# Cross-attention with the latent keys in front, turned once per batch, and the combined output weights made in pairs

## The chip, the cores and the metric

The kernel is one program on 1 core of a Trainium2 chip. The metric is the device time of one execution in microseconds (us); lower is better. The kernel before took 360.32 us, the median of 3 runs (358.68 to 360.5).

## What is computed

Three sublayers, each with a residual: cross-attention of 8 batches of 32 latents to 512 context rows and to themselves, latent attention over 256 tokens, and a linear layer.

```python
# x (8, 32, 512), ctx (8, 512, 512); H, KV, HD = 16, 4, 96
hidden = concatenate([context, latents], axis=1)          # 544 keys of each batch
q = latents @ Wq.T; k = hidden @ Wk.T; v = hidden @ Wv.T  # 16 query heads share 4 key heads
attn = softmax(q @ k.T / sqrt(96)); x = x + (attn @ v) @ Wo.T
# latent attention, 32 heads, causal; q_lora 192, kv_lora 64, nope 128, rope 64, v 128
q = rms_norm(x @ wq_a.T) @ wq_b.T; kv_up = rms_norm(kv_c) @ wkv_b.T
x = x + softmax(q_nope @ k_nope.T + q_pe @ k_pe.T) @ v @ wo.T
x = x + layernorm(x) @ weight.T + bias
```

The order of the keys inside a softmax does not matter, as long as scores and values use the same order.

## The kernel before, in words

Every engine has its own instruction list, written out by hand, and the engines wait for each other by semaphores. Products that need full precision are made of three matmuls on a high and a low part of each operand (`three`, L1182).

**Head.** TensorE (PE) runs `WARM` = 7 matmuls on zeros (L1238), then the first batch's keys (`first_keys`, L1219 to L1224), values, and the latents' keys, queries and values (`NPRO` units). The latents' keys leave through `klst` and six DMAs of the queue of SyncE (SP) to `klat` (L370); ScalarE (ACT) waits for their landing (`s_klat`) before it sends its own query DMAs (L639) and goes on copying units out.

**Cross-attention.** Per batch b and key head g (8 x 4 steps) a step is: scores of one key head for 4 query heads x 32 latents = 128 rows and 544 keys into two PSUM banks of 272 columns each (`scores`); the largest value on VectorE (DVE, L926); exponentials on ACT into `pr` (L651); division by the sum on DVE (L932, L933); PE turns `pr` by four transposes of 128 x 128 for the context keys (L1328, PSUM bank `B_TURN`) and a fifth of 128 x 32 for the latent keys (L1329, a free corner of a score bank, `latents_turned`); ACT copies the four out as `pt` (L677), DVE the fifth into rows 0 to 31 of `pt4` (L960), whose other rows are zero; PE multiplies with the values, four matmuls (L1308) and a fifth for the latents (L1310), into 128 columns of bank `B_OUT` (`attended`); DVE places the result in `outT`, one copy of 96 x 96 and three of 32 x 32 (`o_out`, L910, L913), and counts `s_placed`. PE waits for `s_placed` before it writes `B_OUT` again. Between these, PE projects keys and values of the following batches, or in the last two batches multiplies with the output weights (`wox`). Latent keys and values of a batch come by SP's DMAs (`latent_keys` into columns 512 to 543 of `kt`, `latent_values` into rows 0 to 31 of the fifth value block, L363). `each_batch` runs batches 1 to 4 in a loop of two rounds, the others are written out.

**Latent attention, first part.** PE multiplies the two query weights (`absorb_raw`, L1380), turns the products (`absorb`, L1388, L1389), makes the latents (`latents`, L1398) and turns the normalised latents (`turn_queries`). There are four such products m; m = 0 and 2 use two banks, m = 1 and 3 two others, so `absorb_raw(3)` waits until DVE has read m = 1 completely: `pe.wait_ge(s_absorbed_low, 4)`. DVE reads each m in two steps, `absorbed_low_first` (L1010) and `absorbed_low_rest` (L1017), between the norms of token halves t = 0 and 1 (`rms`, L1023 to L1038):

```python
                if t == 0:
                    absorbed_low(0)
                    absorbed_low_first(1)
                else:
                    absorbed_low_rest(1)
```

**Latent attention, second part.** `combine(p)` (L1475) multiplies value and output weights of a pair of heads into one bank, ACT and DVE split it into high and low (`combined_high` L761, `combined_low` L1104), and `product` (L1182, tiles `wc`, `och`, `ocl`) uses it, three matmuls for each pair of heads and token half. `weighted` (L1491) is probabilities times latents. The order on PE around the change is the list `combine(8)`, `product(0, 0, 0, 4)`, `combine(9)`, `product(0, 0, 4, 6)` and so on to `combine(15)`. Banks follow from p (`cbank`), and `combine(p)` waits until DVE has read the one before in its bank.

Of the kernel before, what the change touches and what calls it, by code (L numbers as in the profile page):

```python
# [15 lines left out]
ALU = mybir.AluOpType  # L16
# [31 lines left out]
WARM = 7  # L48
# [49 lines left out]
def build(nc, A, out):  # L98
    with ExitStack() as ctx:
# [29 lines left out]
        small = sb("small", [P, 208])  # L129
# [8 lines left out]
        (wq,), (kt1, v1, qc1, vlst), (wah, wal, was, mraw1, mraw2), (wo3, wf16, wf), (wc3,) = overlay(  # L138
# [3 lines left out]
             ("vlst", [P, TT, KVD], F32)],  # L142
# [38 lines left out]
        (klat, kst, pr, pt, pt4), (wrs, woxh2, wa01), (wrs_, qpe), (wrs__, ocl) = overlay(  # L181
            "r_misc", 25216,
            [("klat", [HD, 2, KV, TOK], F32R), ("kst", [P, 2, NK, CTX], F32R),
             ("pr", [P, KEYS], F32), ("pt", [P, 512], F32), ("pt4", [P, P], F32)],
# [56 lines left out]
        s_scores, s_negmax, s_exps, s_probs, s_turned, s_probsT, s_probsT_lat, s_attended, s_placed = (  # L241
            sem(n) for n in ("s_scores", "s_negmax", "s_exps", "s_probs", "s_turned", "s_probsT", "s_probsT_lat",
                             "s_attended", "s_placed"))
# [36 lines left out]
        mx, nm, rs, ri = (small[:, 32 + 4 * i:36 + 4 * i] for i in range(4))  # L280
        ssq = small[:, 48:52]
        vb, sdb, rrb, ntb = (small[:, 192 + 4 * i:196 + 4 * i] for i in range(4))
        mmx = [small[:, 64 + 16 * w:80 + 16 * w] for w in range(4)]
        msum = [small[:, 128 + 16 * w:144 + 16 * w] for w in range(4)]
# [36 lines left out]
        def latents_turned(g):  # L321

            return ps[0:S, sbank(g) + 1, HALF:HALF + P]
# [9 lines left out]
        def _(sp):  # L333
# [13 lines left out]
            def keys(b, par):  # L347

                for j in range(NK):
                    sp.wait_ge(s_k_out, NK * b + j + 1)  # L350
                    for r, g, at, n in blocks_of(j):
                        sp.dma_start(bits(kt[par][at:at + n, :, g, 0:CTX]),
                                     bits(kst[r:r + n, :, j, :])).then_inc(s_keys, 16)

            def latent_keys(b, par):

                for half in range(2):
                    sp.dma_start(bits(kt[par][:, half, :, CTX:KEYS]),
                                 bits(klat[:, half, :, bass.ds(S * b, S)])).then_inc(s_latent_keys[par], 16)
# [21 lines left out]
            sp.wait_ge(s_zeroed, 4)  # L381
# [16 lines left out]
            def follow(b, par):  # L398
# [41 lines left out]
            sp.wait_ge(s_attended, KV * (B - 1))  # L440
# [25 lines left out]
        def _(pool):  # L466
# [10 lines left out]
            pool.memset(pt4[:], 0.0).then_inc(s_zeroed, 1)  # L477
# [78 lines left out]
        def _(act):  # L556
# [91 lines left out]
            def exps(n, g):  # L648

                act.wait_ge(s_negmax, n + 1)  # L650
                act.activation(pr[:].rearrange("p (a k) -> p a k", a=2), ps[:, sbank(g):sbank(g) + 2, 0:HALF], ACT.Exp,  # L651
# [153 lines left out]
        def _(dve):  # L805
# [100 lines left out]
            def o_out(b, g):  # L906

                dve.wait_ge(s_attended, KV * b + g + 1)
                o, c = ps[:, B_OUT, 0:P], bass.ds(S * b, S)
                dve.tensor_copy(outT[0:HD, OG * g:OG * g + OG, c],  # L910
                                o[0:HD, 0:OG * S].rearrange("p (h s) -> p h s", h=OG)).then_inc(s_placed, 1)
                for i in range(OG):
                    dve.tensor_copy(outT[HD:P, OG * g + i, c], o[32 * i:32 * i + 32, OG * S:P]).then_inc(s_placed, 1)  # L913

            def o_split(g):

                dve.wait_ge(s_placed, OPIECES * (KV * (B - 1) + g + 1))
# [11 lines left out]
            def scaled(n, g):  # L929
# [3 lines left out]
                dve.tensor_scalar(pr[:], pr[:], ri[:, g:g + 1], None, ALU.mult).then_inc(s_probs, 1)  # L933
# [49 lines left out]
            dve.wait_ge(s_zeroed, 4)  # L983
# [657 lines left out]
```

## Time and profile before

| what | value |
|---|---|
| time of the profiled execution | 359.88 us |
| its span, first to last instruction | 358.1 us |
| around the span | 1.8 us |
| median of 3 runs | 360.32 us |
| PE busy | 347.0 us, 97% |
| DVE busy | 206.8 us, 58% |
| ACT busy | 130.7 us, 36% |
| POOL (GpSimd) busy | 93.2 us, 26% |
| share of PE in the chain that ended last | 88% |

The span is what the trace covers; changes are worked out against it. A busy share is an average over stages; which engine a stage waits for is read from the chain of waits and from the stage's own rows. A matmul's busy time in the trace is longer than its step, because matmuls overlap; steps are read from the chain.

### The profile page before, as it was taken

To read this page: it belongs to the slowest core of one execution; us is meant where nothing else is said; L and a number is where in the kernel's file an instruction comes from. 1 tells how busy PE (TensorE), PEld (TensorE's weight loads), DVE (VectorE), ACT (ScalarE), POOL (GpSimd) and SP (SyncE) were. 2 spreads that over 40 slices of the span, in tenths; PEclk is the share of its full clock that TensorE was granted. 3 is DMA by queue.
4 is the path that set the end of the run, shared out by engine and by line. 5 is a ranking of instruction groups with operands and counts; after the bars stand their busy time and mean duration, and the time that the engine had idled before them with its cause. 6 is when DMAs were issued, how large, how long until landed. Compare 5 with 4: busy or idle time off the path is not lost.

```text
span 358.1 us, 6421 instructions
## 1 busy us (share of the span) xinstructions
PE 347.0 (97%) x2370; PEld 302.6 (85%) x2370; DVE 206.8 (58%) x525; ACT 130.7 (36%) x272; POOL 93.2 (26%) x80
## 2 busy tenths in 40 slices
PE   8999899999999999999999999999997999999995
PEld 6899898999999999999999999989875986644583
DVE  3863554455544635545446456355866676985646
ACT  3432223452433324224233346453325433453500
POOL 1454710280230330420410538570000000412000
PEclk9999999999999999999999999999999999999999
DMA  7999435926655244244253474998959300420001
GB/s 246 380 275 225 108 111 170 248 82 192 237 169 154 64 110 137 64 131 114 64 155 92 124 255 118 291 403 326 236 219 392 146 2 2 178 117 2 0 0 59
DMA packets 29337, 57.24 MB, mean 160 GB/s; under 512 B 9601, under 2 KB 13313, under 8 KB 28033
## 3 DMA queue, kind: packets, MB, share of 16 engines
q1 hardware_dynamic: 26768, 54.67, 49.5%
q10 hardware_dynamic: 2544, 2.25, 2.2%
q8 instruction: 16, 0.26, 0.3%
q14 instruction: 9, 0.07, 0.1%
HBM read 37.11 MB, written 4.06 MB: 115 GB/s over the span
## 4 chain that ended last, share of the span: by engine, by line
PE 88%; DVE 6%; DMA 2%; ACT 1%; SPq 1%; issue 1%; ACTq 0%; POOL 0%; DVEq 0%; POOLq 0%
PE ps L1182 58%; PE ps L1308 8%; PE ps L1328 4%; PE ps L1475 4%; PE ps L1310 2%; DMA klat<-klst 2%; PE ps L1238 2%; PE ps L1453 2%; PE ps L1398 1%; PE ps L1380 1%; PE ps L1437 1%; PE ps L1438 1%; SPq L370 1%; PE ps L1329 1%; PE ps L1232 1%
## 5 line engine op out<-in xcount | busy, mean ns | idle before, releaser
L470 POOL TENSOR_TENSOR hl<-raw,hh 128x512 fp32r<-128x512 f32 x24 | 31.7, 1341 | 110.9 <-DVE hh L837 110.9
L651 ACT ACTIVATE pr<-ps,small 128x544 f32<-128x544 f32 x32 | 22.8, 714 | 87.6 <-DVE small L926 81.1
L926 DVE TENSOR_REDUCE small<-ps 128x1 f32<-128x544 f32 x32 | 23.2, 724 | 47.2 <-PE ps L1182 47.2
L1182 PE MATMUL ps<-wvh,hh 128*128 128x384 f32 x128 | 44.6, 348 | 0.4 <-DVE kst L849 0.2
L1182 PE MATMUL ps<-wvl,hh 128*128 128x384 f32 x128 | 43.0, 336 | 0.0
L1182 PE MATMUL ps<-wvh,hl 128*128 128x384 f32 x128 | 42.9, 335 | 0.0
L1182 PE MATMUL ps<-hh,wkh 128*128 128x512 f32 x84 | 33.9, 404 | 0.3 <-DVE hl L893 0.3
L1308 PE MATMUL ps<-pt,v 128*96 128x128 f32 x256 | 33.2, 273 | 0.0
L1182 PE MATMUL ps<-hl,wkh 128*128 128x512 f32 x84 | 32.8, 390 | 0.0
L1182 PE MATMUL ps<-hh,wkl 128*128 128x512 f32 x84 | 32.8, 390 | 0.0
L1308 PEld LDWEIGHTS ps<-pt,v 128*96 128x96 f32 x256 | 29.7, 163 | 0.5
L1182 PE MATMUL ps<-kt,qc 96*128 96x272 f32 x192 | 29.3, 288 | 0.0
L1182 PEld LDWEIGHTS ps<-kt,qc 96*128 96x128 f32 x192 | 27.8, 188 | 1.4
L1182 PEld LDWEIGHTS ps<-wvh,hh 128*128 128x128 f32 x128 | 24.1, 188 | 1.4 <-DVE kst L849 0.9
L932 DVE RECIPROCAL small<-small 128x1 f32<-128x1 f32 x32 | 5.2, 164 | 33.5 <-ACT pr L651 33.5
L1182 PEld LDWEIGHTS ps<-wvh,hl 128*128 128x128 f32 x128 | 24.1, 188 | 0.0
L1182 PEld LDWEIGHTS ps<-wvl,hh 128*128 128x128 f32 x128 | 24.0, 188 | 0.0
L539 POOL TENSOR_TENSOR pm<-pm,small 128x512 f32<-128x512 f32 x4 | 4.2, 1050 | 74.0 <-DVE small L1088 74.0
L849 DVE TENSOR_TENSOR kst<-ps,kst 128x512 fp32r<-128x512 f32 x24 | 16.3, 688 | 12.2 <-ACT kst L646 10.8
L1182 PE MATMUL ps<-wc,och 128*128 128x512 f32 x64 | 22.0, 405 | 0.5 <-DVE ocl L1111 0.5
L612 ACT COPY v<-ps 128x384 f32<-128x384 f32 x32 | 15.1, 474 | 19.3 <-PE ps L1182 19.1
L677 ACT COPY pt<-ps 128x512 f32<-128x512 f32 x32 | 19.0, 594 | 4.0 <-PE ps L1310 3.6
(204 smaller groups left out, 786.7 us busy)
## 6 DMA issues: line engine op xcount, KB each, us to landing
wo<-in_wob SPq DMA_DIRECT2D x4, 2048.0 KB, 8.0
raw<-in_ctxT SPq DMA_DIRECT2D x28, 256.0 KB, 4.4
kt<-kst SPq DMA_DIRECT2D x16, 384.0 KB, 4.0
kt<-kst SPq DMA_DIRECT2D x16, 256.0 KB, 3.7
wq<-in_wqT SPq DMA_DIRECT2D x3, 1024.0 KB, 14.5
woxr<-in_woxT SPq DMA_DIRECT2D x3, 1024.0 KB, 8.0
wqb<-in_wqbn SPq DMA_DIRECT2D x1, 3072.0 KB, 12.0
kt<-kst SPq DMA_DIRECT2D x16, 128.0 KB, 3.9
```

Of the source, the lines that this page charges most:

```text
L470: pool.tensor_tensor(hl[par][:, k, :], raw[:, k, :], hh[par][:, k, :], ALU.subtract).then_inc(s_ctx_low, 1)
L612: act.copy(vv[par][:, i, :], ps[:, vbank(b, par, i), 0:KVD]).then_inc(s_v_out, 1)
L651: act.activation(pr[:].rearrange("p (a k) -> p a k", a=2), ps[:, sbank(g):sbank(g) + 2, 0:HALF], ACT.Exp, bias=nm[:, g:g + 1], accum_out=r ...
L677: act.copy(pt[:], ps[:, B_TURN, :]).then_inc(s_probsT, 1)
L849: dve.tensor_tensor(kst[:, 1, j, :], ps[:, kbank(b, par, j), :], kst[:, 0, j, :], ALU.subtract).then_inc(s_k_out, 1)
L926: dve.tensor_reduce(nm[:, g:g + 1], ps[:, sbank(g):sbank(g) + 2, 0:HALF], AX.XY, ALU.max, negate=True).then_inc(s_negmax, 1)
L1182: mm = pe.matmul(o, w, m, start=first and i == 0, stop=last and i == 2)
L1238: pe.matmul(ps[:, B_LAT, 0:TOK], kpT[:, 0, 0:P], kpT[:, 0, :], start=True, stop=True)
L1308: pe.matmul(o, vv[par][:, j, HD * g:HD * g + HD], pt[:, P * j:P * j + P], start=(j == 0), stop=False)
L1310: pe.matmul(o, vv[par][:, NV, HD * g:HD * g + HD], pt4[:], start=False, stop=True).then_inc(s_attended, 1)
L1328: pe.transpose(ps[:, B_TURN, P * j:P * j + P], pr[:, P * j:P * j + P], ident[:])
L1475: mm = pe.matmul(ps[KL * odd:KL * odd + KL, cbank(p), :], wvn[:, h, :], wo[h // 8][:, h % 8, :], start=True, stop=True)
```

## The change

Latent keys take columns 0 to 31 of the scores and of `kt`, context keys columns 32 to 543. `pr` is 640 columns wide, and key head g's 544 columns begin at 32 g (`probs`), so the next head overwrites a head's context columns and leaves its latent columns; after the fourth head columns 0 to 127 hold the latent columns of all four. In batches 0 to 6 PE turns them by one transpose of 128 x 128 at g = 3, DVE makes one copy `pt4` of 128 x 128, and the latent rows of the values lie block by block: key head g's 32 rows by 96 columns at partitions 32 g, the rest of the block zero, which takes four DMAs instead of one (`latent_values`). The four results of a batch share bank `B_OUT`, 128 columns each. The four latent matmuls of a batch (`attended_lats`) run together at the beginning of the next batch, counted by a semaphore of their own (`s_attended_lat`), and `o_out` places all four heads by one copy of 96 x 384 and three of 32 x 128. In the last batch every head is turned, multiplied and placed by itself as before, the latent transpose now being 128 x 128. `WARM` is 5. The clearing of `pt4` is gone. In the first part of latent attention DVE reads m = 1 completely before the norm of t = 1. In the second part combines 9 and 10, 11 and 12, 13 and 14 are neighbours on PE, and products come in blocks of four pairs.

```diff
-WARM = 7
+WARM = 5
...
-             ("pr", [P, KEYS], F32), ("pt", [P, 512], F32), ("pt4", [P, P], F32)],
+             ("pr", [P, KEYS + S * (KV - 1)], F32), ("pt", [P, 512], F32)],
...
-            return ps[0:S, sbank(g) + 1, HALF:HALF + P]
+            return ps[:, sbank(g) + 1, HALF:HALF + P]
+
+        def probs(g, first, last):
+
+            return pr[:, S * g + first:S * g + last]
...
-                sp.dma_start(vv[par][0:S, NV, :], vlat[bass.ds(S * b, S), :]).then_inc(s_latent_values[par], 16)
+                for g in range(KV):
+                    c = slice(HD * g, HD * g + HD)
+                    sp.dma_start(vv[par][S * g:S * g + S, NV, c], vlat[bass.ds(S * b, S), c]
+                                 ).then_inc(s_latent_values[par], 16)
...
                     if not first:
-                        sp.wait_ge(s_attended, KV * b)
+                        sp.wait_ge(s_attended_lat, b)
                     latent_values(b + 1, 1 - par)
...
-            def o_out(b, g):
-
-                dve.wait_ge(s_attended, KV * b + g + 1)
-                o, c = ps[:, B_OUT, 0:P], bass.ds(S * b, S)
-                dve.tensor_copy(outT[0:HD, OG * g:OG * g + OG, c],
-                                o[0:HD, 0:OG * S].rearrange("p (h s) -> p h s", h=OG)).then_inc(s_placed, 1)
+            def o_out(b, first, last):
+
+                n, c = last - first, bass.ds(S * b, S)
+                o = ps[:, B_OUT, P * first:P * last].rearrange("p (g h s) -> p g h s", g=n, s=S)
+                to = outT[:, OG * first:OG * last, c].rearrange("p (g h) s -> p g h s", g=n)
+                dve.tensor_copy(to[0:HD], o[0:HD, :, 0:OG]).then_inc(s_placed, 1)
                 for i in range(OG):
-                    dve.tensor_copy(outT[HD:P, OG * g + i, c], o[32 * i:32 * i + 32, OG * S:P]).then_inc(s_placed, 1)
+                    dve.tensor_copy(to[HD:P, :, i], o[32 * i:32 * i + 32, :, OG]).then_inc(s_placed, 1)
...
-                    dve.wait_ge(s_turned, n + 1)
-                    if not (first and g == 0):
-                        dve.wait_ge(s_attended, n)
-                    dve.tensor_copy(pt4[0:S, :], latents_turned(g)).then_inc(s_probsT_lat, 1)
-
-                    if g >= 1:
-                        o_out(b, g - 1)
-                    elif not first:
-                        o_out(b - 1, KV - 1)
+                    if last or g == KV - 1:
+                        dve.wait_ge(s_turned, n + 1)
+                        if last and g > 0:
+                            dve.wait_ge(s_attended, n)
+                        elif not first:
+                            dve.wait_ge(s_attended_lat, b)
+                        dve.tensor_copy(pt4[:], latents_turned(g)).then_inc(s_probsT_lat, 1)
+
+                    if g == 0 and not first:
+                        dve.wait_ge(s_attended_lat, b)
+                        o_out(b - 1, 0, KV)
...
                 if t == 0:
                     absorbed_low(0)
-                    absorbed_low_first(1)
-                else:
-                    absorbed_low_rest(1)
+                    absorbed_low(1)
...
-                if not (is_first(b) and g < 2):
-                    pe.wait_ge(s_probsT_lat, KV * b + g - 1)
+                if left(b) == 0 and g >= 2:
+                    pe.wait_ge(s_probsT_lat, B + g - 2)
+                elif g == 1 and not is_first(b):
+                    pe.wait_ge(s_probsT_lat, b)
...
+            def attended_lats(b, par):
+
+                pe.wait_ge(s_probsT_lat, b + 1)
+                pe.wait_ge(s_latent_values[par], 32 * (b + 2 - par))
+                for g in range(KV):
+                    mm = attended_lat(par, g)
+                mm.then_inc(s_attended_lat, 1)
...
-                    pe.transpose(latents_turned(g), pr[:, CTX:KEYS], ident[:]).then_inc(s_turned, 1)
+                    if left(b) == 0 or g == KV - 1:
+                        tr = pe.transpose(latents_turned(g), pr[:, 0:P], ident[:])
+                    tr.then_inc(s_turned, 1)
                     if g > 0:
                         attended(b, par, g - 1)
                     elif not is_first(b):
                         attended(b - 1, 1 - par, KV - 1)
+                        attended_lats(b - 1, 1 - par)
...
             product(0, 0, 0, 4)
             combine(9)
-            product(0, 0, 4, 6)
             combine(10)
-            product(0, 0, 6, HP)
+            product(0, 0, 4, HP)
             combine(11)
-            product(0, 1, 0, 3)
             combine(12)
+            product(0, 1, 0, 4)
             weighted(1)
-            product(0, 1, 3, 6)
             combine(13)
-            product(0, 1, 6, HP)
             combine(14)
+            product(0, 1, 4, HP)
             combine(15)
```

How the order moves, first on PE in the last two batches, where the end of one batch meets the next; `kt,qc` are scores, `ident,pr` the transposes, `pt,v` the value matmuls, `woxh,oh` the output weights. Before, beginning with the last scores ahead of batch 7:

```order
L1182 MATMUL ps<-kt,qc 128x272 x6
L1328 MATMUL ps<-ident,pr 128x128 x4
L1329 MATMUL ps<-ident,pr 32x128
L1308 MATMUL ps<-pt,v 96x128 x4
L1310 MATMUL ps<-pt,v 96x128
L1182 MATMUL ps<-woxh,oh 128x512
L1182 MATMUL ps<-woxh,ol 128x512
```

And with the change:

```order
L1192 MATMUL ps<-kt,qc 128x272 x6
L1357 MATMUL ps<-ident,pr 128x128 x4
L1359 MATMUL ps<-ident,pr 128x128
L1319 MATMUL ps<-pt,v 96x128 x4
L1331 MATMUL ps<-pt,v 96x128 x4
L1192 MATMUL ps<-woxh,oh 128x512
L1192 MATMUL ps<-woxh,ol 128x512
```

The latent matmuls of batch 6 stand together (L1331 x4, where one L1310 stood at each step); in the steps g = 0, 1 and 2 of batches 0 to 6 the row of the fifth transpose is gone.

Second on DVE in the first part of latent attention, from the second of t = 0's scaled latents (`ql`) on. Before:

```order
L1038 SCALAR_TENSOR_TENSOR ql<-ps,small,qnw 128x128
L1010 TENSOR_TENSOR wal<-ps,wah 128x512
L1017 TENSOR_TENSOR was<-ps,was 64x512
L1010 TENSOR_TENSOR wal<-ps,wah 128x512
L1023 TENSOR_SCALAR small<-small 128x1
L1025 TENSOR_SCALAR small<-small 128x1
```

And with the change:

```order
L1050 SCALAR_TENSOR_TENSOR ql<-ps,small,qnw 128x128
L1022 TENSOR_TENSOR wal<-ps,wah 128x512
L1029 TENSOR_TENSOR was<-ps,was 64x512
L1022 TENSOR_TENSOR wal<-ps,wah 128x512
L1029 TENSOR_TENSOR was<-ps,was 64x512
L1035 TENSOR_SCALAR small<-small 128x1
L1037 TENSOR_SCALAR small<-small 128x1
```

The second `was` row, which `absorb_raw(3)` waits for, stood nine rows further down, behind the whole norm of t = 1 and its two `ql` rows, and now stands in front of them.

Third on PE in the second part, from `combine(9)` on. Before, `combine(9)`, two pairs, `combine(10)`:

```order
L1475 MATMUL ps<-wo,wvn 64x512 x2
L1182 MATMUL ps<-wc,och 128x512
L1182 MATMUL ps<-wc,ocl 128x512
L1182 MATMUL ps<-wc,och 128x512 x2
L1182 MATMUL ps<-wc,ocl 128x512
L1182 MATMUL ps<-wc,och 128x512
L1475 MATMUL ps<-wo,wvn 64x512 x2
```

And with the change, `combine(9)` and `combine(10)` in one row, four pairs, then the next two combines:

```order
L1507 MATMUL ps<-wo,wvn 64x512 x4
L1192 MATMUL ps<-wc,och 128x512
L1192 MATMUL ps<-wc,ocl 128x512
L1192 MATMUL ps<-wc,och 128x512 x2
L1192 MATMUL ps<-wc,ocl 128x512
L1192 MATMUL ps<-wc,och 128x512 x2
L1192 MATMUL ps<-wc,ocl 128x512
L1192 MATMUL ps<-wc,och 128x512 x2
L1192 MATMUL ps<-wc,ocl 128x512
L1192 MATMUL ps<-wc,och 128x512
L1507 MATMUL ps<-wo,wvn 64x512 x4
```

PE changes between the two kinds of matmul less often; the number of matmuls is the same.

## Rows read from the trace of the kernel before

**Rows 1.** The page: granted TensorE clock in tenths, 40 slices.

```profile
PEclk9999999999999999999999999999999999999999
```

**Rows 2.** Waits of PE over the span: total us, times, longest us.

```profile
PE ps L1380 <- DVE was L1017: 2.2, 1, 2.2
...
PE ps L1182 <- ACT qst L632: 1.2, 1, 1.2
```

**Rows 3.** The chain in time order, one step of batch 4: start us, us, what.

```profile
160.35 0.44 PE ps L1328 x4
160.79 0.11 PE ps L1329
160.90 0.87 PE ps L1308 x8
161.77 0.22 PE ps L1310 x2
161.99 4.87 PE ps L1182 x24
```

**Rows 4.** Groups of instructions on DVE by form: busy us, mean ns; idle before.

```profile
L913 DVE COPY outT<-ps 32x32 f32<-32x32 f32 x48 | 9.0, 187 | 1.5
L960 DVE COPY pt<-ps 32x128 f32<-32x128 f32 x32 | 8.7, 271 | 0.0
```

**Rows 5.** Waits of SP's queue, batches 1 to 2 (95 to 125 us).

```profile
SPq L358 <- PE ps L1182: 3.3, 1, 3.3
```

**Rows 6.** SP's DMA issues in order of time, batch 0: start us, us for the issues.

```profile
68.92 0.43 SPq L363 DMA_DIRECT2D v<-vlat_scratch  x1
...
76.82 3.12 SPq L345 DMA_DIRECT2D raw<-in_ctxT  x4
```

**Rows 7.** Instructions of DVE in order of time, first part of latent attention.

```profile
274.23 0.15 DVE L1023 TENSOR_SCALAR small<-small 128x1 f32<-128x1 f32 x1
...
276.10 0.34 DVE L1038 SCALAR_TENSOR_TENSOR ql<-ps,small,qnw 128x128 f32<-128x128 f32 x1
276.48 0.68 DVE L1017 TENSOR_TENSOR was<-ps,was 64x512 fp32r<-64x512 f32 x1
```

**Rows 8.** Instructions of PE in order of time, the same stage.

```profile
273.48 1.52 PE L1380 MATMUL ps<-wqb,wkn 128*64 128x192 f32 x16
277.21 1.52 PE L1380 MATMUL ps<-wqb,wkn 128*64 128x192 f32 x16 [2.22 <-DVE was L1017]
281.24 0.36 PE L1182 MATMUL ps<-qlah,wrh 128*128 128x256 f32 x1 [0.17 <-issue]
```

**Rows 9.** The chain in time order, second part of latent attention.

```profile
317.17 3.01 PE ps L1182 x12
320.18 1.01 PE ps L1475 x4
321.19 1.59 PE ps L1182 x6
...
335.59 1.87 PE ps L1475 x8
```

**Rows 10.** Warm-up line L1238 (ns min/median/max, first, last start); DVE in time order.

```profile
L1238 PEld LDWEIGHTS ps<-kpT x14: 191/337/337, 1.5 to 6.7; 128*128 128x128 f32 x14
...
5.28 0.56 DVE L855 TENSOR_TENSOR wkl<-wst,wkh 128x384 fp32r<-128x384 f32 x1
```

**Rows 11.** The chain in time order, head.

```profile
1.53 5.75 PE ps L1238 x14
7.28 0.23 PE ps L1219
...
31.89 6.00 DMA klat<-klst
```

**Rows 12.** Stretches: length, busy of each engine, PEclk, DMA share, GB/s.

```profile
32.00:34.00 2.00, 2.00 (x19) 2.00 (x19) 0.65 (x1) 0.39 (x1) 1.64 (x2) 1.00 1.15 213
36.00:37.00 1.00, 1.00 (x11) 1.00 (x10) 0.69 (x1) 0.00 (x0) 0.64 (x2) 1.00 0.10 33
```

More of the change, by code:

```diff
@@ L137, in build @@
             [("qsn", [P, NPAIR, TOK], F32), ("ptm", [P, 4, 512], F32)])
-        (wq,), (kt1, v1, qc1, vlst), (wah, wal, was, mraw1, mraw2), (wo3, wf16, wf), (wc3,) = overlay(
+        (wq,), (kt1, v1, qc1, vlst, pt4), (wah, wal, was, mraw1, mraw2), (wo3, wf16, wf), (wc3,) = overlay(
             "r_wq", 32768,
@@ L238, in build @@
         s_q_high, s_q_low = sem("s_q_high"), sem("s_q_low")
-        s_scores, s_negmax, s_exps, s_probs, s_turned, s_probsT, s_probsT_lat, s_attended, s_placed = (
+        s_scores, s_negmax, s_exps, s_probs, s_turned, s_probsT, s_probsT_lat, s_attended, s_attended_lat, s_placed = (
             sem(n) for n in ("s_scores", "s_negmax", "s_exps", "s_probs", "s_turned", "s_probsT", "s_probsT_lat",
-                             "s_attended", "s_placed"))
+                             "s_attended", "s_attended_lat", "s_placed"))
         s_wox_high, s_wox_low = sem("s_wox_high"), sem("s_wox_low")
@@ L279, in build @@
         va, sd, rr, nt = (small[:, 16 + 4 * i:20 + 4 * i] for i in range(4))
[L280 to L284, printed above, removed]
+        nm, rs, ri = (small[:, 32 + 4 * i:36 + 4 * i] for i in range(3))
+        ssq = small[:, 44:48]
+        vb, sdb, rrb, ntb = (small[:, 188 + 4 * i:192 + 4 * i] for i in range(4))
+        mmx = [small[:, 60 + 16 * w:76 + 16 * w] for w in range(4)]
+        msum = [small[:, 124 + 16 * w:140 + 16 * w] for w in range(4)]
         block = ctx.enter_context(nc.Block())
@@ L439, in _ @@
             sp.dma_start(wkn[:], A["wkn"]).then_inc(s_wqb, 16)
-            sp.wait_ge(s_attended, KV * (B - 1))
+            sp.wait_ge(s_attended_lat, B - 1)
             sp.wait_ge(s_rope_saved, 96)
@@ L1296, in attended, with attended_lat @@
             def attended(b, par, g):
-                n = KV * b + g
+                n, last = KV * b + g, left(b) == 0
+                pe.wait_ge(s_probsT, n + 1)
                 if g == 0:
                     pe.wait_ge(s_v_out, NV * (b + 1))
-                    pe.wait_ge(s_latent_values[par], 8 * (b + 2 - par))
-                pe.wait_ge(s_probsT, n + 1)
-                pe.wait_ge(s_probsT_lat, n + 1)
-                if not (is_first(b) and g == 0):
-                    pe.wait_ge(s_placed, OPIECES * n)
-                o = ps[0:HD, B_OUT, 0:P]
-                for j in range(NV):
-                    pe.matmul(o, vv[par][:, j, HD * g:HD * g + HD], pt[:, P * j:P * j + P],
-                              start=(j == 0), stop=False)
-                pe.matmul(o, vv[par][:, NV, HD * g:HD * g + HD], pt4[:], start=False, stop=True
-                          ).then_inc(s_attended, 1)
+                    if not is_first(b):
+                        pe.wait_ge(s_placed, OPIECES * b)
+                elif last:
+                    pe.wait_ge(s_placed, OPIECES * (b + g))
+                for j in range(NV):
+                    mm = pe.matmul(ps[0:HD, B_OUT, P * g:P * g + P], vv[par][:, j, HD * g:HD * g + HD],
+                                   pt[:, P * j:P * j + P], start=(j == 0 and (last or g == 0)), stop=False,
+                                   skip_group_check=True)
+                if last:
+                    pe.wait_ge(s_probsT_lat, B + g)
+                    if g == 0:
+                        pe.wait_ge(s_latent_values[par], 32 * (b + 2 - par))
+                    mm = attended_lat(par, g)
+                mm.then_inc(s_attended, 1)
+            def attended_lat(par, g):
+                return pe.matmul(ps[0:HD, B_OUT, P * g:P * g + P], vv[par][:, NV, HD * g:HD * g + HD], pt4[:],
+                                 start=False, stop=True, skip_group_check=True)
+            def attended_lats(b, par):
+                pe.wait_ge(s_probsT_lat, b + 1)
+                pe.wait_ge(s_latent_values[par], 32 * (b + 2 - par))
+                for g in range(KV):
+                    mm = attended_lat(par, g)
+                mm.then_inc(s_attended_lat, 1)
             project(1, 1, 0, KC)
@@ L1372, in absorb_raw @@
                 elif m == 1:
-                    pe.wait_ge(s_placed, OPIECES * KV * B)
+                    pe.wait_ge(s_placed, OPIECES * (B - 1 + KV))
                 else:
```

30 lines of the change are left out of this document (16 added, 14 removed).

## The prediction

> **What bounds the kernel now.** The page comes first: PE is busy in nearly the whole span, at the full granted clock in all forty slices [rows 1]. Then the waits of PE: the longest is 2.2 us, one place, and the second that matters here is 1.2 us in the head [rows 2]. So a change is worth what it takes from PE's own steps, or from one of these few waits. What a step costs is read from the chain, not from the busy time of a matmul. One step of cross-attention is four transposes of 0.44, the latent transpose of 0.11, eight records of value matmuls of 0.87, two latent records of 0.22, and 4.87 of projections and scores, 6.51 us in all without a wait [rows 3]. The thirty other steps are alike up to the last batches, where they are shorter. DVE, ACT, POOL and SP run beside it with idle time in each step.
>
> **The sum** is made against the profiled execution: 358.1 us of span and 1.8 around it, 359.88, which is 0.44 below the median of 360.32. Gains in the span are taken off the median. A measurement of this kernel can tell about 0.5%, 1.8 us, from no change.
>
> **Cross-attention, PE.** Before there are 32 latent transposes, with the change 7 (one in each of batches 0 to 6) and 4 in the last batch: 21 fewer. Each takes 0.11 on the chain [rows 3], and nothing waits in its place, since before and after it PE's own work follows at once: 21 x 0.11 = 2.3 us. The wider one (128 x 128 for 128 x 32) is priced by the four of 128 x 128 in the same rows, 0.44 / 4 = 0.11, the same. The latent value matmuls stay 32 and only move. Bounds: 2.3 at most; 0 at least, if DVE or ACT were what PE really kept pace with.
>
> **Cross-attention, the others.** DVE loses three `pt4` copies of 0.27 and twelve of its sixteen placing copies of a batch [rows 4]; that was idle time beside PE, worth nothing to the end. The new copies are not in the trace. Three of 32 x 128 are like L960's form, 0.27 each; the one of 96 x 384 lies between 0.27 and the 0.69 of a row of 512 elements such as L1017 [rows 4, 7]. They make 1.1 to 1.5 us in one piece at the start of a batch. The new wait on `s_attended_lat` stands before it; behind it on DVE are two `hh` casts and the next maximum, which can begin only when the scores at the end of the step are there. PE wants `s_placed` at g = 1, one step of 6.5 us later, and the shared bank therefore costs nothing. PE's own new wait at the batch's start, on `pt4`, is met by a copy that DVE made a step earlier. If the cover were gone it would be 1.5 us for each of seven batches.
>
> **SP.** Each batch issues three more DMAs for the latent values, 0.43 each [rows 6], 1.3 us. They stand ahead of the next latent keys and context in SP's queue, and before those SP waits for the last scores anyway, 3.3 us where the wait is shortest [rows 5]. So they are covered. The values are needed only at the batch's end. In the head the same three stand ahead of the context of batch 2, which is cast only in batch 0's own steps.
>
> **Latent attention, first part.** Here is the 2.2 us wait. `absorb_raw(2)` runs from 273.48 for 1.52 and ends at 275.0; `absorb_raw(3)` starts at 277.21, behind DVE's L1017 of m = 1 [rows 8]. DVE does that step at 276.48, after the norm of t = 1, which it begins at 274.23 [rows 7]. With the change L1017 runs first: 274.2 + 0.7 = 274.9, so PE goes on at 275.0. The norm of t = 1 then begins 0.7 later, and its end, 276.10 + 0.34 = 276.44, becomes 277.1. PE has `absorb_raw(3)` until 276.5 and two transposes, and waits for this norm until 277.15 where it began the same transposes at about 278.9. The new wait is 0.35 long and in the place of the old one. After them come sixteen more transposes of 0.11 and 0.17 of issue [rows 3, 8], so the queries begin near 277.15 + 0.2 + 1.8 + 0.2 = 279.3 in place of 281.24: gain 1.9. What comes late next is the split of the turned latents on ACT and DVE, which has those 1.8 us of transposes as its cover in both orders. Bounds: 2.2, the whole wait, and 0, if a wait for ACT, which also takes its root 0.7 later, ate it all.
>
> **Second part.** From 317.17 to 337.46 PE does sixteen pairs in six blocks and seven combines in six places [rows 9]. Two pairs in a block take 1.59 and four 3.01, so a block is 0.17 to 0.2 plus 0.7 for each pair; a combine alone takes 1.01, two together 1.87, so a pair saves 0.15. With the change there are four blocks and four places: 2 x 0.2 + 2 x 0.15 = 0.7, and `weighted(1)` now follows matmuls of the other kind, which takes 0.1 back: 0.6. The neighbours' waits are met: `combine(10)` needs the split of 7, which DVE finishes before the first block ends, and `combine(12)` the split of 10, which has a block and a combine, 3.9 us, for one cast of ACT and one subtraction of DVE of about 0.7 each. Bounds 0 and 0.8.
>
> **Warm-up.** Fourteen records take 5.75 us up to 7.28 [rows 11]; two matmuls fewer are four records, 1.6 us. The first keys' last operand is there at 5.28 + 0.56 = 5.84 [rows 10], so PE begins them 1.3 earlier, a few of them slowly, and the first chain is some 1.0 ahead. That lead runs into the landing of `klat`. Its last DMA is issued at 31.89 and takes 6.00 [rows 11]. The 16 DMA engines are full until 34 (share 1.15), then drain: 0.10 at 36 to 37, hardly more than one engine of sixteen (0.06) still at work [rows 12]. An engine with a backlog ends when it ends, whenever its last piece was queued, and PE already waits 1.2 us there for ACT [rows 2]. I take 0 for the warm-up, with 1.0 as the upper bound, and 1.0 the other way if slow matmuls ate the lead.
>
> Of the clock the trace shows this: the page grants full speed throughout [rows 1], yet the warm-up's weight loads take 337 ns until the last ones, which take 191 [rows 10]; the array ran at its lower level, 1.2 GHz, until shortly before the last load at 6.7, with PE busy all the way. With the change ten records end at 1.53 + 4.1 = 5.6, and PE idles 0.2 to 0.3 us before that point. The Trainium skill, TensorE: Matmul & The Clock Gate, section "What's actually happening", says that the low clock is the default and that activity releases it. By that rule the gap could put the release off; that this case would lose by it no row here shows. As a mechanism of this kernel: the 36 matmuls of the first keys take 0.23 each at full speed [rows 11] and at the ratio 337 to 191 some 0.4, 0.17 more each, so a release that comes after half of them costs 3 us in the head, less the lead of 1.0 and what the `klat` wait hides: up to 2 us at the end.
>
> **Sum:** 2.3 + 1.9 + 0.6 + 0 = 4.8. The profiled execution would take 355.1, the median 355.5 us, 1.3% faster.
>
> **Rivals.**
> (1) The lead of the warm-up gets through, because the `klat` DMAs land earlier when issued earlier. For it: issue and landing are both on the chain. Against it: the full engines. 355.5 - 1.0 = 354.5.
> (2) The wait for L1017 is replaced by one as long, for ACT's root or the turned latents: 355.5 + 1.9 = 357.4. For it: DVE, ACT and PE hand over nine times in this stretch, with each step a few tenths.
> (3) The clock's release is put off: 355.5 + 2 = 357.5.
> (4) The change doesn't do what it says on the chain: PE's step is set by the others, and the transposes' 2.3 is lost: 357.8. Against it: no step of the batches is among PE's long waits [rows 2].
> (5) Slower: SP becomes late. Four issues of 0.43 are covered; but issues in a crowded moment take 0.78 (3.12 / 4 [rows 6]) and more. It decides once three extra issues pass the 3.3 us that SP waits, 1.1 each; then latent keys and context are late and PE waits in each batch. At 2 us each, four issues for the one of 0.43 are 7.6 more, 4.3 past the cover, in six batches 26 us; at 1.5 each 5.6 more, 2.3 past it, 14 us: 355.5 + 14 = 369. The speed of the issues in these rows speaks against it.
>
> **Chances.** Forecast 0.60, (1) 0.17, (2) 0.11, (3) 0.05, (4) 0.04, (5) 0.03. The range takes in the forecast, (1), (2) and most of what single runs scatter: 353.7 to 357.5. Faster by over 0.5% (below 358.5) hold all but (5) and a little of (2) to (4): 0.94; within 0.5%: 0.04; slower 0.02.
>
> **What would show it.** In the profile of the changed kernel: the chain's steps in batches 0 to 6 with g below 3 lack the 0.11 row and are 6.4 us long, with eight latent records, 0.87, at a batch's start. PE's 2.2 us wait is gone, with one near 0.35 for `ql` instead. The product stretch is near 19.7 us for 20.3. The first keys begin near 5.9, while the step after the `klat` landing begins at about 39.6 as before and PE's wait there is near 2 us. PE waits of over 0.2 us inside the batches, or `klat` landing a full 1 us earlier, would make it wrong.

## The result, and the profile after

The changed kernel took 355.82 us, the median of 11 runs (355.39 to 359.01), beside 359.79 for the kernel before (11 runs, 358.68 to 360.5): ratio 0.9901, 95% interval 0.9882 to 0.9919, faster by 3.6 to 4.0 us. The forecast was 355.5, for a gain of 4.8. The profiled execution took 356.59 us with a span of 354.8, for 358.1 before: 3.3 shorter. The page of the changed kernel:

```profile
span 354.8 us, 6191 instructions
...
PE 343.3 (97%) x2345; PEld 299.6 (84%) x2345; DVE 191.4 (54%) x420; ACT 129.7 (37%) x272; POOL 93.2 (26%) x79
...
PEclk9999999999999999999999999999999999999999
```

DVE lost 15.4 us of busy time (206.8 before) that shows in no lead of the table below; PE lost 3.7. Its longest waits (compare [rows 2]):

```profile
PE ps L1192 <- ACT qst L638: 1.6, 1, 1.6
PE ps L1248 <- POOL kpT L483: 1.5, 1, 1.5
PE ps L1523 <- issue: 1.4, 1, 1.4
PE ps L1229 <- ACT hh L567: 0.9, 1, 0.9
...
PE ps L1437 <- DVE ql L1050: 0.4, 1, 0.4
```

The 2.2 us wait for L1017 is gone and 0.4 stands in its place, as forecast. The row that nobody forecast is the third: 1.4 us in which PE waits for "issue", that is, for nothing that the instruction records show. Where the gain went is read by comparing the start of the same piece in both chains of waits:

| piece | before | after | lead | gained in between |
|---|---|---|---|---|
| first keys (L1219, now L1229) | 7.28 | 6.26 | 1.02 | head 1.0 |
| first projection after the head | 52.87 | 52.57 | 0.30 | klat landing −0.7 |
| start of `absorb_raw` (its L1380, now L1412) | 264.09 | 261.68 | 2.41 | cross-attention 2.11 |
| first queries | 281.24 | 276.92 | 4.32 | norm and L1017 1.91 |
| `weighted(0)` (L1491, now L1523) | 312.85 | 308.52 | 4.33 | 0.0 |
| first products | 317.17 | 314.58 | 2.59 | **−1.74** |
| last products | 337.46 | 334.18 | 3.28 | combines in pairs 0.69 |

Three of the four terms of the sum are there nearly to the tenth. 1.74 us went in one place. The chain of waits there, in order of time (start us, us, what):

```profile
307.51 1.01 PE ps L1507 x4
308.52 1.04 PE ps L1523 x31
309.56 1.40 issue
310.96 0.44 PE ps L1523
...
311.42 0.59 ACT och L773
...
312.04 2.50 DVE ocl L1121 x4
...
314.58 3.03 PE ps L1192 x12
317.61 1.87 PE ps L1507 x8
319.47 2.99 PE ps L1192 x12
```

`weighted(0)` is 16 matmuls in plain f32, and the trace has two records for each such matmul, 32 in all. In the kernel before they follow each other in 1.13 us. Here 31 of them run and PE stops for 1.40 before the last, without a semaphore; everything behind, ACT's `och` first, is later by that and a little more, 1.74, since the last record then takes 0.44. Further down the same rows are as forecast: combines in twos, 1.87, then four pairs, 3.0.

A step of cross-attention (batch 4) in the chain, to be laid beside [rows 3]:

```profile
158.39 0.44 PE ps L1357 x4
158.82 0.11 PE ps L1359
158.93 0.87 PE ps L1319 x8
159.81 4.87 PE ps L1192 x24
164.67 0.44 PE ps L1357 x4
165.11 0.87 PE ps L1319 x8
165.99 0.87 PE ps L1331 x8
166.86 4.94 PE ps L1192 x30
```

The fifth transpose, 0.11, stands at one step of the batch, and the latent value matmuls stand together as 0.87. PE waits for nothing between them.

### The profile page after: what moved, and what is told of

The parts are those of the page before. It is cut to its first block, busy times and chain, and to the rows that moved or that the text cites. A ratio compares the mean times of both kernels' runs of the same rounds, so it can differ in the third digit from the quotient of the medians.

```text
span 354.8 us, 6191 instructions
## 1 busy us (share of the span) xinstructions
PE 343.3 (97%) x2345; PEld 299.6 (84%) x2345; DVE 191.4 (54%) x420; ACT 129.7 (37%) x272; POOL 93.2 (26%) x79
## 4 chain that ended last, share of the span: by engine, by line
PE 86%; DVE 7%; DMA 3%; ACT 2%; issue 1%; SPq 0%; ACTq 0%; DVEq 0%
PE ps L1192 59%; PE ps L1319 8%; PE ps L1357 4%; PE ps L1507 4%; PE ps L1331 2%; DMA klat<-klst 2%; PE ps L1485 2%; DMA raw<-in_ctxT 1%; PE ps L1469 1%; PE ps L1470 1%; PE ps L1229 1%; DVE hl L899 1%; PE ps L1412 1%; PE ps L1230 1%; DVE kst L855 1%
## 5 line engine op out<-in xcount | busy, mean ns | idle before, releaser
L855 DVE TENSOR_TENSOR kst<-ps,kst 128x512 fp32r<-128x512 f32 x24 | 16.3, 688 | 19.4 <-ACT kst L652 18.9
```

The lines of the kernel that those rows point to most:

```text
L855: dve.tensor_tensor(kst[:, 1, j, :], ps[:, kbank(b, par, j), :], kst[:, 0, j, :], ALU.subtract).then_inc(s_k_out, 1)
```

## The suspect, and what the trace says of it

PE's instructions are brought by DMA packets while it runs. The page's table of queues has a queue for this, "q8 instruction", with 16 packets of 16 KB in the span. That it is PE's is a reading: PE has 4690 of the page's 6191 instructions (2345 matmuls, 2345 weight loads), and the only other instruction queue, q14, moved 0.07 MB for q8's 0.26; the experiments below bear it out. Of the stretch from the issue of the last 2 MB output weight load (`wo3`, now L465) on, the DMA view of the changed kernel, cut at 308.50, shows the load alone:

```profile
q1 hardware_dynamic: 88, 1.44, 84.1%
...
wo<-in_wob SPq DMA_DIRECT2D x1, 2048.0 KB, 8.5
```

And from 308.50 to 309.50 the instruction packet among the load's:

```profile
q1 hardware_dynamic: 22, 0.36, 89.2%
q8 instruction: 1, 0.02, 5.5%
```

In the kernel before, the view of 303.00 to 308.12, that is up to the issue of the same load:

```profile
DMA packets 1, 0.02 MB, mean 3 GB/s; under 512 B 0, under 2 KB 0, under 8 KB 0
## 3 DMA queue, kind: packets, MB, share of 16 engines
q8 instruction: 1, 0.02, 1.5%
```

There the packet runs alone, five us ahead of the load; with the change it runs in the load's middle. **Theory F** (fetch): the change took matmuls out in front (21 transposes, two warm-up matmuls), so the edge of PE's instruction block falls at a later place of the program, while SP issues `wo3` at the same place (308.12 and 303.78, both at the start of a combine). The fetch of the next block then stands behind the load, and PE runs dry one record before the end of `weighted(0)`. The rivals: **S**, a wait that the new order of the products makes; **A**, that the attention gain can't reach the end, because `och` on ACT sets the second part; **W**, the shorter warm-up.

The Trainium skill, Runtime: NRT & Kernel Launch, section "Instruction fetch mechanics", says that an engine's sequencer fetches blocks of 16 KiB, 256 instructions, through its own DMA queue while it executes, and that crossing a block's edge is "mostly hidden". The size of the packets agrees. That it is hidden holds for the kernel before; in the changed one the same crossing shows as 1.40.

## The experiments

Twelve kernels ran. The ratio behind each time is to the kernel before on the same chip (360.05 of 19 runs, 359.41 of 7, 359.98 of 17 for the three groups: e1 to e4; e5 and e7 to e9; e6 and e10 to e12). One correction to the expectations ahead of all: where one of them gives a time for an instruction fetch (304.76, 306.16 and the like) it was read from the start of the record and not of the span, which is 11.2 us later, and it belongs to an earlier packet. The table in the section after next has the right ones.

**e1**, the changed kernel again, without an edit.

> The changed kernel once more. It took 355.82 us (median) for 359.79 before, and its profiled execution (span 354.8) has a pause of 1.40 us of PE in weighted(0), before the last of its 32 records, with no releaser. Theory A, the pause is late instruction fetch at this place of PE's program and comes in every execution: it stands here again at the same record, 1 to 2 us long. Theory B, a chance of that execution: it is absent here, and the span is 353.1 to 353.5.

355.48 us (355.12 to 357.55, 5 runs), ratio 0.9865 [0.9848, 0.9881]. The pause is there again, behind the 31st matmul, 1.21 long. It belongs to the kernel, not to one execution. The ratios say something else too: the same kernel gave 0.9901 [0.9882, 0.9919] above and 0.9865 here, 0.0036 or 1.3 us apart, with intervals that don't meet. A difference of that size between two runs is not shown by time alone, and most of what follows is therefore read from the chains of waits.

**e2**, the changed kernel with the old order of combines and products.

```diff
+            product(0, 0, 4, 6)
             combine(10)
-            product(0, 0, 4, HP)
+            product(0, 0, 6, HP)
...
```

> The changed kernel with the old order of combines and products. Step 'second part' of the prediction: the product stretch, 19.60 us in the changed kernel's chain, is 20.3 again, so 0.6 to 0.7 slower than the changed kernel. Rival: the order is worth nothing at the end, time the same as the changed kernel within 0.2. If the pause in weighted(0) comes from the place in PE's instruction list it is still there, since the number of instructions ahead of it is the same.

357.06 us (355.25 to 359.47, 10 runs), 0.9919 [0.9897, 0.9942]: 1.2 to 1.6 slower than the changed kernel by medians; its interval meets that of the first measurement of the changed kernel and not that of e1. From the first products at 315.37 to the last at 335.59 it takes 20.22 us, for 19.60 in the changed kernel: the 0.6 of this part is gone again. The pause stays, 1.48 at 309.04, behind the same 31 records. S falls.

**e3**, the kernel before with the attention part alone (`WARM` 7, old norm, old products).

> The kernel before with the cross-attention part alone (WARM 7, old norm order, old products). Prediction: 21 transposes of 0.11 less, 2.1 to 2.3 us faster than before, 0.994. Rival 4: nothing. By the changed kernel's chain the stretch from the first V projection of batch 1 to the turn is 2.12 shorter. If it also gets a pause in weighted(0) the time is only 0.4 to 0.9 faster.

359.93 us (358.0 to 361.94, 10 runs), 0.9994 [0.9972, 1.0017]: no gain at all. Yet its chain reaches `absorb_raw` at 261.94, 2.15 ahead of before. Its chain of waits further on:

```profile
309.71 1.01 PE ps L1509 x4
310.72 1.03 PE ps L1525 x27
311.75 1.50 issue
313.24 0.67 PE ps L1525 x5
...
313.94 0.59 ACT och L773
```

`och` begins at 313.94, before at 314.01: all of the 2.1 was lost between. The stop lies after 27 records and no longer after 31. This kernel has two warm-up matmuls more, four records, and the stop is four records earlier. That is what an edge counted in PE instructions would do, and no semaphore stands there.

**e4**, the kernel before with the norm's order alone.

```diff
-                    absorbed_low_first(1)
-                else:
-                    absorbed_low_rest(1)
+                    absorbed_low(1)
```

> The kernel before with the earlier absorbed_low(1) alone. Prediction: PE's 2.2 us wait for L1017 goes, one of 0.35 for the second ql takes its place, 1.9 us faster, 0.995. Rival 2: a wait as long takes its place, no gain.

357.93 us (356.61 to 359.92, 4 runs), 0.9925 [0.9902, 0.9947]: 2.1 to 2.7 faster, the 1.9 of the sum and a little of scatter. The wait left is 0.4 for `ql`. There is no pause; no PE instruction was taken out.

**e5**, the changed kernel with `WARM` 7.

> The changed kernel with WARM 7. Forecast of the prediction: the lead of the shorter warm-up is lost at the landing of klat, so the time equals the changed kernel's within 0.3 us, klat lands at the same 37.6 to 38.2. Rival 1: 1.0 slower. Theory F also says that the pause moves 4 records towards the start of weighted(0), from behind record 31 to behind record 27, and stays.

355.9 us (355.68 to 356.97, 4 runs), 0.9898 [0.9882, 0.9915]: the changed kernel's time. The first projection starts at 52.76 for 52.57, `klat`'s last DMA takes 31.55 to 37.6 in place of 31.67 to 37.63. The pause is 1.32, behind 27 records. W falls: with the old warm-up the pause is there too. That the warm-up's edit is worth nothing, as forecast, is what these two executions show; the landing scatters more than their difference (see e7).

**e8**, the changed kernel with `wo3`, and `wf16` behind it, issued one scores stage later. The same DMAs, the same PE program.

```diff
             sp.wait_ge(s_queries, 2 * NQUAD)
+            sp.wait_ge(s_mla_scores, 2)
             sp.dma_start(wo3[:], A["wob"][:, 24:32, :]).then_inc(s_wo[3], 16)
```

> The changed kernel; SP waits for latent_scores(1) before it loads the last output weights wo3 and wf16, some 4 us later. Theory F: PE's pause in weighted(0) is the fetch of a block of its instructions, which starts when PE reaches latent_scores(1) and sits behind that 2 MB load (the fetch starts at 304.8, the load is issued at 303.8; in the kernel before the fetch comes at 306.2 and the load at 308.1, and there is no pause). Then the pause (1.2 to 1.5, with 0.3 of a later first record) is gone and the time is 1.7 us below the changed kernel. Rival G: the block is late in itself, whatever the load: pause as before. Rival H: wo3 comes too late for combine(12), a PE wait there of over 0.5 us.

355.09 us (353.14 to 356.57, 4 runs), 0.9892 [0.9863, 0.992]. The 1.7 us less that were expected aren't in the median, and the times, 3.4 us apart, don't tell. The chain of waits does:

```profile
305.81 1.01 PE ps L1508 x4
306.82 1.13 PE ps L1524 x32
...
307.98 0.59 ACT och L774
```

The 32 records run through, and no combine waits for its weights. The pause went with nothing changed but the time of loads that PE doesn't need there: F stands, and A falls, since `och` starts as soon as PE is done. This execution, 353.14, was also fast for another reason, in the head, which the edit doesn't touch: see e7.

**e9**, the changed kernel with 24 matmuls of one column in the head, under PE's wait for `klat`, as padding; the load stays.

```diff
+                if m == 8:
+                    for _ in range(24):
+                        pe.matmul(ps[0:1, bank, 0:1], kpT[:, 0, 0:1], kpT[:, 0, 0:1], start=True, stop=True)
```

> The changed kernel with 24 matmuls of one column more on PE ahead of unit 8 of the head (about 96 instructions, 0 to 1 us of time in a place where PE waits for ACT anyway). Theory F: the block's edge and the start of its fetch move 96 instructions back in the program, the fetch starts at 299 to 301, ahead of the load of wo3, and the pause in weighted(0) is gone without another in its place: 1.7 us less, plus 0 to 1 for the extra matmuls. Rival G: the pause moves back to latent_scores(1) with its full size.

354.77 us (354.63 to 355.08, 4 runs), 0.987 [0.9854, 0.9887], no pause. More instructions, 48 matmul records that take 1.27 us, and the time lies between the two measurements of the changed kernel. The fetch, at 297.48, runs well ahead of the load, whose first packet is at 304.65 as before the edit (304.74). So it is not the load in flight by itself that stops PE.

**e7**, the changed kernel with batch 1's context load issued behind the `klat` DMAs and not in front of them.

```diff
             keys(0, 0)
-            context(1)
...
+            context(1)
             sp.wait_ge(s_klat, 16 * 6)
             latent_keys(0, 0)
```

> The changed kernel with the load of batch 1's context (1 MB) issued behind the six klat DMAs instead of ahead of them. If klat lands late because the DMA engines have a backlog, it lands 2 to 2.6 us earlier, PE's wait for ACT's qst in the head goes and the chain is up to 1.5 us shorter, unless the context then is late for DVE (hh of batch 1, at 48). If klat's landing is set by its own issue and latency, it lands at 37.6 as before.

354.7 us (354.47 to 354.95, 4 runs), 0.9868 [0.9851, 0.9884]. PE's 1.6 us wait in the head is gone and the first projection starts at 50.89, 1.7 earlier. The DMA engines are no longer full while `klat` goes out: stretches of e7 (length, busy time of each engine, granted clock, DMA share, GB/s), where the changed kernel has a share of 0.99, 1.08 and 1.11 in the same ones:

```profile
28.00:30.00 2.00, 2.00 (x20) 2.00 (x18) 0.65 (x2) 0.69 (x2) 0.00 (x0) 1.00 0.59 174
30.00:32.00 2.00, 2.00 (x19) 2.00 (x18) 0.62 (x2) 0.39 (x1) 0.70 (x1) 1.00 0.63 151
32.00:34.00 2.00, 2.00 (x19) 2.00 (x18) 1.00 (x2) 0.39 (x1) 1.64 (x2) 1.00 0.64 190
```

ACT goes on at 34.01 and not at 37.63. The pause is still there, 1.04 at 307.95.

One execution of each kernel can't show what this is worth, since the head scatters. SP goes on behind the landing of `klat` at 34.07 here and at 33.83 and 34.78 in e10 and e12, which have the same edit; in the eleven profiled executions without it that is between 35.84 and 38.33. The 35.84 is e8's: there PE doesn't wait for `qst` either, and the first projection starts at 50.80, as early as in e7. The earlier landing is shown by three against eleven. By its ratio e7 is ahead of the first measurement of the changed kernel, 0.9901, and level with the second, 0.9865, so its 1.7 us are not shown by time.

**e12**, e7 with `WARM` 7.

> The changed kernel with the context load after the klat DMAs and seven warm-up matmuls in place of five. With the landing of klat freed from the load's backlog, a head lead can get through or not. If the landing still sets the step behind it, as now with five, the project step begins again near 50.9 and the time is that of the edit with five, 354.7 us. If the lead of two warm-up matmuls is worth its 0.8 us once the landing follows its issue, the step begins near 51.7 and the time is 355.5.

355.0 us (353.25 to 355.98, 6 runs), 0.9862 [0.9841, 0.9884]. The first projection starts at 51.98, 1.09 later than in e7: once `klat` doesn't stand behind the load, the two warm-up matmuls are worth 1.1. The second expectation had the start. The time lies between the two expected ones. In the profiled execution the pause is missing, which I had not expected: its fetch began 1.9 ahead of the load's first packet (table below), which gives back the 1.04 that e7 loses. Whether the other five had it is not known; they lie between 353.25 and 355.98.

**e11**, e3 with e8's edit: the attention part alone, `wo3` later.

> The kernel before with only the attention part of the change (latent keys in front, one turn for each batch), and wo3 issued one scores stage later. The attention part alone was 2.15 us ahead at the end of cross-attention and gave no gain in the end. If the instruction fetch behind the wo3 load took those 2.1 us, this one has no pause behind 300 us and keeps them: 2 us faster than the kernel before, near 357.7. If the 2.1 us are lost for another reason in the second part of latent attention (och on ACT), the time stays within 0.5 us of the kernel before.

358.23 us (358.15 to 358.63, 4 runs), 0.9957 [0.9942, 0.9972], where e3 had 0.9994 [0.9972, 1.0017]. From the first projection (53.30, in this execution 0.43 later than before) to `absorb_raw` (262.41) it is 209.11 for 211.22: 2.11 less, and with the pause gone its first products start at 315.49 for 317.17. The attention part is worth 2.1, and in e3 the fetch took it: its `weighted(0)` takes 3.20 us (1.03, 1.50 and 0.67) for 1.13. The two times agree with this, with intervals that just touch.

**e6**, the kernel before with the new order of combines and products alone.

> The kernel before with only the new order of combines and products in the second part of latent attention. The sum of the forecast gives 0.6 us for it, between 0 and 0.8: 4 blocks of products for 6 and 4 places of combines for 6. The changed kernel with the old order was 1.2 slower by medians, with an interval that holds 0.6. The stretch of products and combines should be near 19.6 us for 20.3, and no pause stands ahead of it, since everything in front is as before and the fetch runs ahead of the load. Expected 0.5 to 0.8 faster, ratio 0.998; a ratio above 1.0005 would speak against the term, one under 0.996 says that it hides something else.

359.67 us (356.95 to 360.87, 12 runs), 0.9994 [0.9975, 1.0014]. The time can't tell 0.6 from nothing. The chain can: from the first products at 316.70 to the last at 336.29 it takes 19.59, before 20.29, so 0.70, without a pause. The same 0.69 as in the changed kernel.

**e10**, the changed kernel with the edits of e7 and e8 together.

> The changed kernel with the two edits that gained alone put together: the context load of batch 1 is issued after the latents' key DMAs in the head, and the 2 MB load of the last output weights (wo3) is issued one scores stage later. If PE's instruction fetch waits behind wo3 and the landing of klat behind the context load, the two gains lie in different stages and add: the pause of 1.0 to 1.5 us after the x31 combines is gone and the step behind the klat landing begins near 50.9. From about 354.7 of the context edit alone less 1.0 to 1.7: 353.0 to 353.7 us, 1.8% faster than the kernel before. If the second gain was only scatter of the head, 354.7. If the pause turns up elsewhere, at least 354.7 with a piece named issue of over 1 us on the chain behind 300 us.

353.35 us (352.89 to 354.48, 5 runs), 0.9823 [0.9806, 0.984]: 6.4 us faster than the kernel before, and faster than either edit alone. Its interval lies below that of e7 (0.9851 to 0.9884), and by these times the pause costs 1.3 to 1.6 us, little more than the 1.3 by which two measurements of one kernel differed. The chains agree: the first products start 1.54 earlier than in e7, of which 0.15 comes from the head. Its interval also lies below both of the changed kernel's, so the two edits together are shown by time. The chain of waits of e10:

```profile
50.74 10.01 PE ps L1193 x48
...
306.76 1.13 PE ps L1524 x32
...
311.07 3.02 PE ps L1193 x12
...
330.67 9.08 PE ps L1193 x39
```

Beside before: 52.87, 312.85, 317.17 and 337.46, so leads of 2.1, 6.1, 6.1 and 6.8. The gains of all the parts reach the end.

## All fourteen executions side by side

The start of the instruction packet in question and of the load's first packet, from the trace's DMA records in each profiled execution (us of the span); the last column is the piece "issue" in `weighted(0)`:

| kernel | fetch | load's first packet | fetch minus load | pause |
|---|---|---|---|---|
| before | 303.13 | 309.06 | −5.9 | none |
| e4 norm alone | 302.99 | 309.10 | −6.1 | none |
| e6 products alone | 302.70 | 308.60 | −5.9 | none |
| e9 padded | 297.48 | 304.65 | −7.2 | none |
| e11 attention, load later | 307.82 | 311.28 | −3.5 | none |
| e10 both | 303.51 | 306.86 | −3.4 | none |
| e8 load later | 304.12 | 306.93 | −2.8 | none |
| e12 context later, `WARM` 7 | 302.32 | 304.20 | −1.9 | none |
| e7 context later | 306.70 | 303.13 | +3.6 | 1.04 |
| e1 | 309.63 | 305.87 | +3.8 | 1.21 |
| after | 308.54 | 304.74 | +3.8 | 1.40 |
| e3 attention alone | 310.76 | 306.93 | +3.8 | 1.50 |
| e2 old products | 308.10 | 304.21 | +3.9 | 1.48 |
| e5 `WARM` 7 | 308.86 | 304.95 | +3.9 | 1.32 |

Nothing lies between −1.9 and +3.6. In the six with a pause the fetch, 0.89 us long, starts 3.6 to 3.9 us behind the load's first packet, and PE goes on 1.4 to 1.6 us behind the fetch's end. Shown is that the pause comes and goes with this order, both when the load is moved (e8, e10, e11) and when the edge is (e9). Not shown is when the fetch is asked for: e5 and e12 have the same PE program, and only one of them has the pause, so near the edge it may fall either way. In e8, e10, e11 and e12 the fetch starts between 0.9 us before and 2.1 us after the start of the combine that stands ahead of the 96 score records, and the load's first packet comes 1.0 after that start in the changed kernel, in the middle of this range. In the kernel before the fetch is 5.0 ahead of that combine, in e9 6.2.

## Why the prediction was right and where it was wrong

The forecast, 355.5, was 0.3 off the median, and the mechanisms are those of the sum. That it came so near is in part luck: the gain was forecast as 4.8, and was 4.0 by the medians and 3.3 in the profiled executions; the kernel before had a median of 359.79 in this comparison and not the 360.32 from which the forecast was taken off, and the head gave 0.3 that the sum had at 0. One loss was not in the sum, and it matters more than the 0.3.

- **Cross-attention**, 2.3: measured 2.11 (after) and 2.11 (e11), 21 transposes of 0.10. "Nothing waits in its place" held up to `absorb_raw`.
- **First part**, 1.9: 1.91, with the new wait of 0.35 drawn at 0.35. e4 has it alone.
- **Second part**, 0.6: 0.69 and 0.70.
- **Warm-up**, 0: the lead at the first keys was 1.02 (the operand that set it was the cast of the first context piece, ACT at 5.52 for 0.63, and not DVE's L855), at the projection 0.30. The reason given, engines with a backlog end when they end, fits e7 and e12, where the landing came earlier once the load stood behind it. Rival 1 did not come in this pair: `klat` landed 0.3 earlier, not 1.0. Its landing scatters by more than that, though (37.4 to 38.3 in five more executions with seven warm-up matmuls and the load in front, 35.8 to 38.2 in four more with five), so a gain of some tenths isn't excluded.
- **Rival 2** and **rival 4** did not come; nor did **rival 5**: SP's 32 issues for the latent values took 0.42 each at the median and 1.69 at most, and PE waits for none of them. **Rival 3**: the granted clock is full in all slices, and of the first keys' matmul records the first takes 0.47 and the next ones 0.23, the full-speed step of [rows 11].
- **The step that failed** is the sum itself, "2.3 + 1.9 + 0.6 + 0". It priced instructions that go, and took for granted that PE's instructions are there when it wants them. Removing 25 matmul records (x2370 to x2345 on the page) and as many weight loads moved the edge of a fetched block against a 2 MB load: −1.74, the largest miss among the terms, and negative where its lower bounds said 0. The profile before had what was needed to see the risk: q8's packets in the table of queues and the load 5 us behind one of them. Without this loss the profiled gain would have been 5.0, for a forecast of 4.8.

The range, 353.7 to 357.5, held the result since it was wide enough for a loss of a rival's size; none of the rivals was this one.

## What to carry to other kernels

When PE stops for "issue" in the middle of a run of equal matmuls, look at the instruction queue's packets and at what large load is in flight; adding or removing any instruction far ahead can bring or remove such a stop, so judge a part of a change by its own stretch of the chain and not by the total. A large load that nobody needs soon should be issued behind small transfers that somebody waits for (e7) and outside the stretches in which an engine runs through many short instructions (e8); the two together gave 1.5 to 2.8 us more than the change alone, by the ratios of e10 and of the two measurements of the changed kernel. Where PE waits for a landing, look at the landing first: work taken from in front of it was worth 0.2 us at the step behind it while the landing was late (e5 and the changed kernel), and 1.1 when it was early (e7 and e12). And measure the same kernel twice: here its two ratios were further apart than their intervals.

## What the runs showed of the hardware that was not expected

The fetch behind a load, above: e3 lost 2.1 us of gain with it. And PE's clock falls after such stops in some executions. In the profile of e4 PE waits 1.9 us for `klat` (`qst`), and the stretches after it read (length, busy times, granted clock, DMA share, GB/s):

```profile
38.00:40.00 2.00, 0.15 (x2) 0.00 (x0) 1.63 (x2) 0.41 (x2) 1.46 (x2) 1.00 0.17 38
40.00:42.00 2.00, 1.97 (x10) 1.98 (x11) 0.00 (x0) 0.64 (x3) 1.07 (x1) 0.56 0.73 171
42.00:44.00 2.00, 2.00 (x12) 2.00 (x12) 0.43 (x1) 0.65 (x2) 0.66 (x1) 0.59 0.45 133
44.00:46.00 2.00, 2.00 (x19) 2.00 (x18) 0.43 (x1) 0.39 (x1) 1.42 (x2) 1.00 0.59 164
```

The 72 records after the wait took 10.36 us there and 8.83 in the profile of the changed kernel: 1.5 us more, with the clock at its lower level, 1.2 GHz, for most of the first four us. In e2 the same follows the pause: the granted clock is 0.50 from 312 to 314. Over the three groups 24 of 43 executions of the kernel before had a mean clock of 0.995, with a median time of 360.1 us for 359.7 of the others. None of the 19 of e7, e9, e10 and e12 had it, and in their profiles PE doesn't wait for `qst` in the head. But the changed kernel and e1 wait there too and had it in one of 16, and e8, whose profile has no such wait, in one of 4 (0.994). That the waits in the head bring it on is therefore not shown.
